# First attention in chunks of 256 queries: values and sums share a bank, and odd chunks take the freed one

## The chip, the core and the metric

The kernel runs on one core of one Trainium2 chip. The metric is the device time of one execution in microseconds. A core has five engines that run their own instruction streams and wait for each other by semaphores: TensorE (PE in the profile, with its weight loads as PEld), VectorE (DVE), ScalarE (ACT), GpSimd (POOL) and SyncE (SP), which starts transfers.

## What is computed

The input is x[4, 1024, 128]. Two blocks follow one another: a causal attention of 16 heads through a latent of width 32, then a transformer block with a second causal attention (16 heads of width 8) and a mixture of 8 experts. Cut to the part that the change touches:

```python
q = einsum('bld,dhk->blhk', x, Wq)
latent = einsum('bld,dc->blc', x, Wkv_down)          # width 32
k = einsum('blc,chk->blhk', latent, Wk_up)
v = einsum('blc,chk->blhk', latent, Wv_up)
attn = softmax(where(mask, einsum('bqhd,bkhd->bhqk', q, k) / sqrt(64), min), -1)
y = einsum('bhqk,bkhd->bqhd', attn, v)
return einsum('bqhd,hdo->bqo', y, Wout)
```

## The kernel before

Both attentions work in **groups** of four heads of one batch element: 16 groups for the first attention (`FIRST2`), 16 for the second. The first attention works on the 32-wide latent in place of keys and values, with `Wk_up` and `Wv_up` folded into `absorbed_q` and `absorbed_o`. What a group g of the first attention does:

- **queries** (L1066): PE projects the queries of four heads into a tile; DVE splits the tile into a high and a low part (L1448 `q_high`, L1451 `q_low`), SP spreads them over `stack`. Three groups ahead (`RING = 3`).
- **max** (L1076): PE computes scores of a block of 128 queries against all keys that it may see, into one tile of `tile_ps`; DVE reduces them to a maximum per query (L1462). 20 items a group: eight with two heads (up to 512 keys), and, for the longer rows, one head each. They are done for group g+1 while group g is scored. `tile_ps` has two tiles, used in turn by everything that is called a tile here (max, queries, rows, flip, spread, project, qk): the third in a row waits until DVE is through with the first.
- **score** (`score`, L1106): one unit is one head's scores of one block of 128 keys against one chunk of queries, transposed (keys on partitions). It goes to a bank of `score_ps`; ACT takes the exponential into `probs` (`exponential`, L914), and the bank is free again. Two banks serve the first attention; the third, `sum_ps`, holds its sums.
- A **quad** is the four heads of one (chunk, key block). `probs` has room for three quads. Where the block lies on the diagonal, POOL zeroes the triangle (L699).
- **values** and **sums** (L1123, L1132): the quad's `probs` against `latent_rows` and against ones. Four heads go to four strips of 32 columns of the array and run at the same time. Each head's product is two fp32 instructions, so a quad is eight instructions of each kind.
- **drain** (ACT, L917): at a chunk's end the sums go to `sum_inv` and the values to `attended`. `sum_inv` is one buffer, so a drain waits for the flip of the chunk before. **flip** (PE transposes `sum_inv`, DVE takes the reciprocal, L1484), POOL widens it, **spread** (PE transposes back, DVE multiplies `attended`).

A chunk is 512 queries. Chunk 0 has four quads of 512, 384, 256 and 128 columns (only the queries that may see the keys), chunk 1 has eight: four of 512, then 512, 384, 256 and 128 columns. A score matmul is never narrower than 256 columns; its exponential is as narrow as the quad.

Between the batches a chain of other work (`project`, norms, `h`, `qkv`, rotation, `qk`) prepares the second attention, threaded between the steps of the first.

The order on every engine is written when the program is built, by `Plan`: a list scheduler with its own costs that picks, step by step, what PE can begin soonest, with a rank where several could. `place_score`, `place_values` and `choices` hold the rules: a score needs a free place in `probs`, the first values of a chunk need the drain of the chunk before (`chunk_at`, and `pe.wait_ge(chunk_free, chunk)` on the engine), and a drain must wait for the flip before it:

```python
    def may_drain(self):
        _, g, c = self.drains[0]
        return self.flips >= CHUNKS * g + c
```

## Time and profile before

| | us |
|---|---|
| median of three runs | 1813.81 (1812.33 to 1817.2) |
| the profiled execution, its own time | 1810.96 |
| its span, first to last instruction | 1809.2 |
| first attention, first to last sums matmul | about 122 to 922 |

The page that the profiler leaves gives each engine's busy time and its share of the span. In the slices each digit is a fortieth of the span in tenths. The first attention fills roughly the first half, the second goes on to about 1530, and the experts and the last norm follow. PE is the engine with the highest share in both attentions. A PE row's time is modelled and includes the pipeline's depth, so the cost of an instruction in a stream is read from the distance of two starts, not from its length.

### The profile page before, as it was taken

Reading aid. Unit: us, or ns where it says so; the run is one execution under the profiler, and the core shown is the slowest. Engines: PE = TensorE matmul, PEld = TensorE weight load, DVE = VectorE, ACT = ScalarE, POOL = GpSimd, SP = SyncE. Lnnn points to the kernel's source line nnn. Section 1 sums busy time; section 2 is a strip of 40 time slices with the busy share of each in tenths; the row PEclk is TensorE's granted clock in tenths of the full one; section 3 lists DMA queues with packets and bytes.
Section 4 is the critical chain, followed back from the end, with each engine's and each line's share of the span. In section 5 each row is a group of like instructions: output and inputs, shape, how many; then the busy total and the mean of one; then the engine's idle time right before and its main releaser. Section 6 shows DMA issues by size and latency. Waiting matters only on the chain. (4 is left out here: it accounts for less than half of the span.)

```text
span 1809.2 us, 28224 instructions
## 1 busy us (share of the span) xinstructions
PE 1561.8 (86%) x9809; PEld 900.5 (50%) x9809; DVE 1170.5 (65%) x3512; ACT 817.9 (45%) x1857; POOL 358.2 (20%) x469
## 2 busy tenths in 40 slices
PE   4789999999999999999999998999999999439930
PEld 3444554545454445555455555554555554328820
DVE  3674666758568566776667878787878873413326
ACT  1125455354435445354554654565544637013312
POOL 1001111012111211013220131122114104035532
PEclk9769999999999999999998998899988989569975
DMA  3311111112112021210111124011101000014441
GB/s 82 70 36 33 31 37 34 25 36 82 36 37 48 2 83 36 48 37 33 53 24 31 35 107 166 19 31 31 26 15 49 20 2 13 21 39 125 118 106 47
DMA packets 69416, 86.18 MB, mean 48 GB/s; under 512 B 12955, under 2 KB 54954, under 8 KB 68761
## 3 DMA queue, kind: packets, MB, share of 16 engines
q1 hardware_dynamic: 65176, 79.07, 16.6%
q0 software_dynamic: 4096, 5.30, 0.9%
q8 instruction: 78, 1.28, 0.3%
q14 instruction: 66, 0.53, 0.1%
HBM read 31.72 MB, written 29.43 MB: 34 GB/s over the span
## 5 line engine op out<-in xcount | busy, mean ns | idle before, releaser
L1462 DVE CUSTOM_DVE_ANT_0 tile_ps<-tile_ps,late_key 128x128 f32<-128x128 f32 (+7 forms) x1024 | 757.5, 782 | 307.2 <-PE tile_ps L1087 302.5
L914 ACT ACTIVATE probs<-score_ps 128x512 f32<-128x512 f32 (+3 forms) x1536 | 671.6, 494 | 613.8 <-PE score_ps L1106 602.5
L699 POOL TENSOR_SCALAR_AFFINE_SELECT probs<-probs 128x512 f32<-128x512 f32 x256 | 166.2, 650 | 976.5 <-ACT probs L914 976.2
L1106 PE MATMUL score_ps<-stack,latent 98*128 98x512 f32 (+2 forms) x768 | 268.5, 403 | 23.9 <-ACT probs L914 17.1
L1087 PE MATMUL tile_ps<-stack,q_all 96*128 96x512 f32 (+2 forms) x768 | 241.8, 406 | 19.2 <-DVE max_of L1462 18.0
L1087 PE MATMUL tile_ps<-latent,stack 96*128 96x512 f32 (+2 forms) x768 | 231.4, 394 | 13.9 <-DVE max_of L1462 9.2
L1106 PE MATMUL score_ps<-q_all,stack 104*128 104x512 f32 (+2 forms) x768 | 233.7, 389 | 2.4 <-ACT probs L914 2.1
L1087 PEld LDWEIGHTS tile_ps<-stack,q_all 96*128 96x128 f32 x768 | 134.2, 206 | 138.5 <-DVE max_of L1462 92.3
L1106 PEld LDWEIGHTS score_ps<-stack,latent 98*128 98x128 f32 x768 | 136.6, 189 | 133.4 <-ACT probs L914 68.5
L1087 PEld LDWEIGHTS tile_ps<-latent,stack 96*128 96x128 f32 x768 | 125.5, 198 | 119.6 <-DVE max_of L1462 89.2
L1106 PEld LDWEIGHTS score_ps<-q_all,stack 104*128 104x128 f32 x768 | 138.7, 200 | 78.3 <-ACT probs L914 56.0
L1123 PE MATMUL value_ps<-probs,latent_rows 128*32 128x512 f32 (+3 forms) x1536 | 164.5, 500 | 3.0 <-ACT attended L875 0.8
L1123 PE MATMUL value_ps<-probs,x_rows 128*9 128x512 f32 (+3 forms) x1536 | 161.8, 493 | 2.9 <-POOL probs L699 1.9
L1132 PE MATMUL score_ps<-probs,ones 128*32 128x512 f32 (+3 forms) x1536 | 159.1, 486 | 0.0
L1462 DVE DVE_READ_ACCUMULATOR2_ANT max_of<- 128x1 f32 x1024 | 145.9, 142 | 0.0
L1132 PEld LDWEIGHTS score_ps<-probs,ones 128*32 128x32 f32 x1536 | 49.4, 110 | 76.0 <-issue 70.5
L720 POOL DMA_INDIRECT token_out<-expert_out,out_at x64 | 62.5, 977 | 78.4 <-DVE expert_out L1716 60.5
L668 POOL DMA_INDIRECT slots_in<-late x64 | 62.9, 982 | 66.0 <-issue 66.0
L976 ACT ACTIVATE hidden<-score_ps,b 128x512 f32<-128x512 f32 x64 | 43.5, 687 | 66.2 <-PE score_ps L1280 66.0
L703 POOL COPY wide_inv<-turn_inv 128x512 f32<-128x512 f32 x32 | 20.5, 640 | 261.2 <-DVE turn_inv L1484 261.2
L1290 PE MATMUL tile_ps<-w,hidden 128*128 128x128 f32 x512 | 59.6, 275 | 0.0
L1280 PE MATMUL score_ps<-expert_in_t,w_parts 128*128 128x512 f32 x192 | 54.3, 419 | 6.0 <-DVE expert_in_t L1699 2.7
(164 smaller groups left out, 1214.7 us busy)
## 6 DMA issues: line engine op xcount, KB each, us to landing
stack<-q_high SPq DMA_DIRECT2D x128, 128.0 KB
stack<-q_low SPq DMA_DIRECT2D x64, 128.0 KB
q_all<-q_scratch SPq DMA_DIRECT2D x48, 128.0 KB
stack<-k_scratch SPq DMA_DIRECT2D x192, 32.0 KB
expert_in<-slots_in SPq DMA_DIRECT2D x8, 516.0 KB, 5.7
q_scratch<-products SPq DMA_DIRECT2D x8, 512.0 KB, 3.1
slots_in<-attended SPq DMA_DIRECT2D x2, 2048.0 KB, 10.7
token_out<-attended SPq DMA_DIRECT2D x2, 2048.0 KB, 18.6
```

What stands on the lines that cost most here:

```text
L668: pool.indirect_dma_start(out=slots_in, out_offset=bass.IndirectOffsetOnAxis(ap=put_at[:, k, m:m + 1], axis=0), in_=h2_rows[:, m, :], in_o ...
L699: pool.affine_select(out=part, in_=part, compare_op=ALU.is_ge, fill=0.0, base=0, pattern=[[0, GROUP], [1, P]], channel_multiplier=-1).then ...
L720: pool.indirect_dma_start(out=token_out, out_offset=bass.IndirectOffsetOnAxis(ap=out_at[:, e, m:m + 1], axis=0), in_=expert_out[:, e % 2, ...
L914: act.activation(probs[:, GROUP * (quad % PROBS) + h, off:], score_ps[:, s.bank, off:], ACT.Exp, scale=KDIM ** -0.5 if s.g < FIRST2 else H ...
L976: act.activation(hidden[:, c, f, :], score_ps[:, unit % 2, :], ACT.Gelu, bias=b1[:, e, f:f + 1]).then_inc(hid_done, 1)
L1087: last = pe.matmul(tile[:, col:col + wide], queries_of(s.g, h, STACK, slice(P * qb, P * (qb + 1))), keys_of(s.g, h, STACK, slice(k0, k0 + ...
L1106: pe.matmul(bank_at(s)[:, start:], keys_of(s.g, h, ROWS2, slice(P * kb, P * (kb + 1))), queries_of(s.g, h, ROWS2, slice(BANK * c + start, ...
L1123: last = pe.matmul(value_ps[LATENT * h:LATENT * h + (LATENT if s.g < FIRST2 else HD2 + 1), off:], v, probs[:, GROUP * (quad % PROBS) + h, ...
L1132: last = pe.matmul(sum_ps[LATENT * h:LATENT * (h + 1), off:], ones[:, 0:LATENT], probs[:, GROUP * ((QUADS * s.g + s.what) % PROBS) + h, off:],
L1280: mm = pe.matmul(score_ps[:, unit % 2, :], w1_parts[:, e % 2, low_w, P * f:P * (f + 1)], expert_in_t[:, e % 2, low_x, BANK * c:BANK * (c + ...
L1290: last = pe.matmul(tile_ps[:, 1, BANK * c + P * m:BANK * c + P * (m + 1)], hidden[:, c, f, P * m:P * (m + 1)], w2[:, e % 2, f, :], start=f ...
L1462: ins = dve.tensor_tensor_reduce(row, row, late_key[:, SEQ - keys:], 1.0, MASKED, ALU.add, ALU.max, max_of[:, h, qb:qb + 1])
```

## The change

In the first attention alone, a chunk is now 256 queries (`HALF`), four to the group (`PIECES`). A quad is now a chunk against **two** key blocks: the pair fills one score bank of 512 columns, and always in full. A group has 10 quads (1 + 2 + 3 + 4) in place of 12. A score unit is two matmuls of 256 columns, its exponential is always 512 columns. Values and sums are issued for each key block apart, 256 columns wide, or 128 for the second block of the diagonal quad. Values take the left half of a bank, sums the right half, so one bank holds a chunk; even chunks take `value_ps`, odd chunks the bank that was `sum_ps`. The first values of a chunk then wait for the drain of the chunk before the last, not of the last. A drain copies 256 + 256 columns. Both halves of `sum_inv` are filled by two drains, and one flip follows as before. The diagonal quad needs two masks, one for each key block. `attended` gets a fifth place (`KEPT`), so that the next batch's first group need not wait for the projection of the batch before. The number of score banks stays two until the first attention is over. The second attention's tiling is the same as before.

```diff
-QUAD_LIST = [(c, kb, off) for c in range(CHUNKS) for kb, off in key_blocks(c)]
+QUADS1 = [(c, p) for c in range(PIECES) for p in range(c + 1)]
+QUADS2 = [(c, kb, off) for c in range(CHUNKS) for kb, off in key_blocks(c)]
...
+def turn_no(g, c):
+    return CHUNKS * g + (c * CHUNKS // PIECES if g < FIRST2 else c)
+
+def halves_of(q):
+    c, p = QUADS1[q]
+    return [(2 * p, 0, 0), (2 * p + 1, P if p == c else 0, HALF)]
...
     def may_drain(self):
         _, g, c = self.drains[0]
-        return self.flips >= CHUNKS * g + c
+        return self.flips >= turn_no(g, c)
...
         if first:
-            self.special.append((at, "flip", g, c))
+            if c % 2:
+                self.special.append((at, "flip", g, c // 2))
...
-            held = g % GROUPS == 0 and 0 < g < FIRST2 and q == CB - 1 and ("project", g // GROUPS - 1, 1) not in self.passed
-            if kb == 0:
+            held = KEPT <= g < FIRST2 and q == 0 and ("project", (g - KEPT) // GROUPS, 1) not in self.passed
+            if first:
                 while self.drains and self.may_drain():
                     self.drain()
-                held = bool(self.drains)
-                ready = max(ready, self.chunk_at)
+                seen = chunk_no(g, c) - (1 if g < FIRST2 else 0)
+                held = held or len(self.drained) < seen
+                ready = max([ready] + self.drained[max(0, seen - 1):seen])
...
+        def value_bank(g, c):
+            return score_ps[:, 2, :] if g < FIRST2 and c % 2 else value_ps
...
                 if g < FIRST2:
-                    copy(sum_inv[:], sum_ps)
-                    copy(attended[:, g % GROUPS, BANK * c:BANK * (c + 1)], value_ps[:]).then_inc(chunk_free, 1)
+                    copy(sum_inv[:, HALF * (c % 2):HALF * (c % 2 + 1)], value_bank(g, c)[:, HALF:])
+                    copy(attended[:, g % KEPT, HALF * c:HALF * (c + 1)], value_bank(g, c)[:, 0:HALF]).then_inc(chunk_free, 1)
...
+                if s.g < FIRST2:
+                    bank, c = bank_at(s), QUADS1[q][0]
+                    for kb, _, col in halves_of(q):
+                        last = pe.matmul(bank[:, col:col + HALF], keys_of(s.g, h, ROWS1, slice(P * kb, P * (kb + 1))),
+                                         queries_of(s.g, h, ROWS1, slice(HALF * c, HALF * (c + 1))), start=True, stop=True)
+                    last.then_inc(scores_ready, 1)
+                    return
...
-                if kb == 0 and chunk:
-                    pe.wait_ge(chunk_free, chunk)
+                if first and chunk_no(s.g, c) > 1:
+                    pe.wait_ge(chunk_free, chunk_no(s.g, c) - (1 if s.g < FIRST2 else 0))
...
+                for kb, off, col in halves_of(s.what):
+                    for h in range(GROUP):
+                        last = pe.matmul(value_bank(s.g, QUADS1[s.what][0])[LATENT * h:LATENT * (h + 1), HALF + off:], ones[:, 0:LATENT],
+                                         probs[:, at + h, col + off:col + HALF], start=False, stop=True, skip_group_check=True)
```

Since `Plan` picks anew, the change also moves instructions. On PE, the place where a group's queries are projected (here, before, the queries of group 9 amid the scores of group 7; `absorbed_q` names them, `sum_inv` the flip, L1087 the max items):

```order
L1106 MATMUL score_ps<-stack,latent 128x384 x2
L1072 MATMUL tile_ps<-xn_t,absorbed_q 128x512 x2
L1106 MATMUL score_ps<-stack,latent 128x256 x2
L1142 MATMUL tile_ps<-ident,sum_inv 128x128 x4
L1123 MATMUL value_ps<-probs,latent_rows 32x384 x4
L1132 MATMUL score_ps<-probs,ones 32x384 x4
L1106 MATMUL score_ps<-stack,latent 128x256 x2
L1087 MATMUL tile_ps<-latent,stack 128x512 x2
```

The same place of the changed kernel, for another group (L1118 queries, L1199 flip, L1133 max, L1153 score, L1176 values, L1190 sums):

```order
L1133 MATMUL tile_ps<-latent,stack 128x384
L1118 MATMUL tile_ps<-xn_t,absorbed_q 128x512 x2
L1199 MATMUL tile_ps<-ident,sum_inv 128x128 x4
L1133 MATMUL tile_ps<-latent,stack 128x512 x4
L1176 MATMUL value_ps<-probs,latent_rows 32x256 x8
L1190 MATMUL value_ps<-probs,ones 32x256 x8
L1133 MATMUL tile_ps<-latent,stack 128x512 x2
L1153 MATMUL score_ps<-stack,latent 128x256 x4
```

Before, the next tile but one behind the queries is the max item in the last row, with two score units, the flip, a quad of values and sums and two more score units ahead of it. Now that tile is the max item directly behind the flip. This form stands at eight of the groups (queries of groups 3, 4, 5, 6, 9, 10, 13 and 14); at two more (8 and 12) two score units lie between as well; at 7, 11 and 15 a quad of values and sums does.

On PE, the end of a group, where no max items are left to stand between the scores. Before:

```order
L1106 MATMUL score_ps<-stack,latent 128x256
L1123 MATMUL value_ps<-probs,latent_rows 32x384 x4
L1132 MATMUL score_ps<-probs,ones 32x384 x4
L1106 MATMUL score_ps<-stack,latent 128x256 x5
L1087 MATMUL tile_ps<-latent,stack 128x256 x4
```

and after, where `x8` is four score units in a row and `x6` three:

```order
L1190 MATMUL score_ps<-probs,ones 32x256 x8
L1153 MATMUL score_ps<-stack,latent 128x256 x6
L1176 MATMUL score_ps<-probs,latent_rows 32x256 x8
L1190 MATMUL score_ps<-probs,ones 32x256 x8
L1153 MATMUL score_ps<-stack,latent 128x256 x8
```

Counted over the first attention, a score unit stood directly behind another 379 times before (147 times both 512 columns wide, 72 times one of the two 384, 151 times both narrower, 9 times a narrow one and then 512) and does so 289 times now. From the second quad of the second attention on, the steps of the plan are the same as before, one for one.

## Rows read from the trace of the kernel before

**Rows 1.** The page: busy us (share of the span) xinstructions

```profile
PE 1561.8 (86%) x9809; PEld 900.5 (50%) x9809; DVE 1170.5 (65%) x3512; ACT 817.9 (45%) x1857; POOL 358.2 (20%) x469
```

**Rows 2.** Stretches: length, busy PE, PEld, DVE, ACT, POOL (xinstructions), granted clock, DMA

```profile
50.00:922.00 872.00, 819.99 (x5382) 433.85 (x5381) 577.10 (x1585) 403.90 (x921) 123.24 (x182) 0.97 0.17 41
...
460.19:505.83 45.64, 44.54 (x311) 23.06 (x310) 29.08 (x73) 23.33 (x53) 6.20 (x10) 1.00 0.17 37
```

**Rows 3.** Groups by shape, all the run: xcount | busy us, mean ns | idle before

```profile
L1106 PE MATMUL score_ps<-stack,latent 98*128 98x512 f32 x384 | 148.7, 435 | 4.4 <-ACT probs L914 1.6 <-ACT h_t L933 1.2
...
L1106 PE MATMUL score_ps<-stack,latent 98*128 98x256 f32 x256 | 76.8, 360 | 16.0 <-ACT probs L914 13.0 <-ACT x_rows L875 3.0
```

**Rows 4.** PE in order of time, group 7: start us, us, instructions merged

```profile
459.72 0.64 PE L1087 MATMUL tile_ps<-latent,stack 96*128 96x256 f32 x4
460.19 0.62 PE L1106 MATMUL score_ps<-stack,latent 98*128 98x512 f32 x2
460.75 0.64 PE L1123 MATMUL value_ps<-probs,latent_rows 128*32 128x256 f32 x8
461.20 0.61 PE L1132 MATMUL score_ps<-probs,ones 128*32 128x256 f32 x8
461.75 0.74 PE L1087 MATMUL tile_ps<-latent,stack 96*128 96x256 f32 x4
462.33 0.63 PE L1106 MATMUL score_ps<-stack,latent 98*128 98x512 f32 x2
...
491.30 0.63 PE L1106 MATMUL score_ps<-stack,latent 98*128 98x512 f32 x2
491.77 0.63 PE L1087 MATMUL tile_ps<-latent,stack 96*128 96x512 f32 x2
492.39 0.99 PE L1106 MATMUL score_ps<-stack,latent 98*128 98x512 f32 x2
493.21 0.63 PE L1087 MATMUL tile_ps<-latent,stack 96*128 96x512 f32 x2
...
499.01 1.06 PE L1123 MATMUL value_ps<-probs,latent_rows 128*32 128x512 f32 x8
499.89 1.04 PE L1132 MATMUL score_ps<-probs,ones 128*32 128x512 f32 x8
500.87 0.50 PE L1106 MATMUL score_ps<-stack,latent 98*128 98x256 f32 x2
...
504.38 0.55 PE L1106 MATMUL score_ps<-stack,latent 98*128 98x256 f32 x2 [0.36 <-ACT probs L914]
505.13 0.39 PE L1106 MATMUL score_ps<-stack,latent 98*128 98x256 f32 x1 [0.20 <-ACT probs L914]
```

**Rows 5.** PE around the queries projected in group 7, in order of time

```profile
467.66 1.88 PE L1072 MATMUL tile_ps<-xn_t,absorbed_q 128*128 128x512 f32 x4
...
472.11 0.73 PE L1087 MATMUL tile_ps<-latent,stack 96*128 96x512 f32 x2
```

**Rows 6.** DVE at the same place, in order of time

```profile
469.57 1.22 DVE L1448 CAST q_high<-tile_ps 128x1024 fp32r<-128x1024 f32 x1 [0.52 <-PE tile_ps L1072]
470.83 1.22 DVE L1451 TENSOR_TENSOR q_low<-tile_ps,q_high 128x1024 fp32r<-128x1024 f32 x1
471.98 0.25 DVE L1484 RECIPROCAL turn_inv<-tile_ps 128x16 f32<-128x16 f32 x1
```

**Rows 7.** ACT in order of time, exponentials of 512 columns back to back

```profile
496.92 2.01 ACT L914 ACTIVATE probs<-score_ps 128x512 f32<-128x512 f32 x4 [2.15 <-PE score_ps L1106]
```

**Rows 8.** ACT and POOL by shape, 110 to 922 us: xcount | busy us, mean ns

```profile
L914 ACT ACTIVATE probs<-score_ps 128x128 f32<-128x128 f32 x128 | 31.0, 275 | 25.6 <-PE score_ps L1106 25.5
...
L699 POOL TENSOR_SCALAR_AFFINE_SELECT probs<-probs 128x512 f32<-128x512 f32 x128 | 84.1, 657 | 533.0 <-ACT probs L914 533.0
```

**Rows 9.** Waits of PE, whole run: us in total, times, longest

```profile
PE tile_ps L1087 <- DVE q_low L1451: 3.4, 2, 2.3
...
PE value_ps L1123 <- ACT attended L875: 0.8, 2, 0.4
```

More of the change, by code:

```diff
@@ L1126, in values @@
-                if s.g >= FIRST2:
-                    last.then_inc(quad_done, 1)
-            def sums(s):
-                c, kb, off = QUAD_LIST[s.what]
-                for h in range(GROUP):
-                    last = pe.matmul(sum_ps[LATENT * h:LATENT * (h + 1), off:], ones[:, 0:LATENT],
-                                     probs[:, GROUP * ((QUADS * s.g + s.what) % PROBS) + h, off:],
+                if s.g < FIRST2:
+                    for kb, off, col in halves_of(s.what):
+                        for h in range(GROUP):
+                            pe.matmul(value_bank(s.g, c)[LATENT * h:LATENT * (h + 1), off:HALF], latent_rows[:, SB * (s.g // GROUPS) + kb, :],
+                                      probs[:, at + h, col + off:col + HALF], start=kb == 0, stop=True, skip_group_check=True)
+                    return
@@ L1134, in sums @@
+                _, kb, off = QUADS2[s.what]
+                for h in range(GROUP):
+                    v = v_tokens[:, SB * ((s.g - FIRST2) // GROUPS) + kb, GROUP * (s.g % GROUPS) + h, :]
+                    last = pe.matmul(value_ps[LATENT * h:LATENT * h + HD2 + 1, off:], v, probs[:, at + h, off:],
                                      start=kb == 0, stop=True, skip_group_check=True)
                 last.then_inc(quad_done, 1)
+            def sums(s):
+                at = GROUP * (quad_no(s.g, s.what) % PROBS)
+                for kb, off, col in halves_of(s.what):
+                    for h in range(GROUP):
+                        last = pe.matmul(value_bank(s.g, QUADS1[s.what][0])[LATENT * h:LATENT * (h + 1), HALF + off:], ones[:, 0:LATENT],
+                                         probs[:, at + h, col + off:col + HALF], start=False, stop=True, skip_group_check=True)
+                last.then_inc(quad_done, 1)
@@ L1487, in spread @@
                 tile = tile_at(s)
[L1488 removed]
+                part = attended[:, s.g % KEPT, BANK * s.what:BANK * (s.what + 1)]
                 dve.tensor_tensor(part, tile[:, 0:BANK], part, ALU.mult).then_inc(tile_done, 1)
```

129 lines of the change are left out of this document (69 added, 60 removed).

## The prediction, made before the changed kernel ran

> **What bounds the kernel now.** I read the page first: PE is busy 86% of the span, DVE 65%, ACT 45% [rows 1]. Then I cut the span by stretches [rows 2]: in the first attention PE is busy 820 of 872 us, DVE 577, ACT 404, POOL 123, at a granted clock of 0.97; in one group of it (group 7, 45.64 us) PE is busy 44.5 at a clock of 1.00. So the first attention is PE's: what the change costs or gives must show in PE's own stream, as instructions or as gaps between them. The rest of the run (887 us from 922 on) is planned the same as before from the second quad on, and I leave it at its time. The busy time hides the gaps, though, because a PE row includes the pipeline. I therefore read starts [rows 4]: four matmuls of 256 columns take 0.47 us from 459.72 to 460.19, 0.119 each by the third digit that the rounding allows; two of 512 take 0.47 from 491.30 to 491.77, 0.233 each. A gap is what a distance has beyond these.
>
> **The drain is not what PE waits for.** The change's most visible part is that values no longer wait for the last drain. PE's wait for `attended` is 0.8 us in two places of the whole run [rows 9]. That is all that can be had directly. An indirect gain is an order freer for the planner, and I read that from the order.
>
> **More matmul work: +10 us in scores.** A group had 24 units of 512, 8 of 384 (which I put at 0.176, between the two measured ones) and 16 of 256 columns: 5.59 + 1.41 + 1.90 = 8.90 us. Now it has 40 units of two matmuls of 256: 80 x 0.119 = 9.52. Times 16 groups: +9.8 us.
>
> **Values and sums: +7 us.** One kind of a quad takes 0.88 us at 512 columns (499.01 to 499.89), 0.455 at 256 (460.75 to 461.20, 0.45) [rows 4]; by a straight line 0.67 at 384 and 0.24 at 128. The columns of a group stay 4608 a head. Six quads of 512 become twelve halves, 5.28 to 5.46; the eight diagonal ones, 2.73, become 2.78. +0.23 a group and kind, twice, times 16: +7.4 us. The 512 and more extra instructions are paid here and above, so small because starts follow the columns.
>
> **Fewer changes between the two kinds of work: -10 us.** The sums before another kind take 0.98 (499.89 to 500.87) where the values before them take 0.88: 0.10 to leave the strips. Four matmuls right behind sums take 0.58 (461.75 to 462.33) and not 0.47: another 0.11. Two scores ahead of values take 0.56 (460.19 to 460.75) and not 0.47: 0.09 to enter. 0.30 a quad, two quads fewer, 16 groups: -9.6 us.
>
> **Queries: +20 us.** This is the term on which my sign rests. Before, the queries' four instructions start at 467.66 and end about 1.72 later; DVE splits them from 469.57 to 472.05, 1.22 + 1.22 us [rows 5, 6]. The max item that takes the queries' tile next starts at 472.11: PE has filled the split with scores, the flip and a quad of values and sums, and loses about 0.2. Now the flip is the only work between, 0.45 us. The end of the queries to the start of DVE is 0.2 (469.38 to 469.57), the split 2.48, the release 0.05: 2.73 less 0.45 is 2.3 us in which PE stands. Nothing can pass it: the max item stands next in PE's stream, no score is left (three quads fill `probs`), and the values behind it need a drain that waits for the flip, which DVE takes only after the split. Eight groups have this form, two have two score units more (0.47) between, 1.8 each: 18.4 + 3.6 = 22 us, less 10 x 0.2 that such places lose now: +20. That such a wait can be seen whole: the longest wait of a max item for `q_low` is 2.3 us, once in this run [rows 9]. Bounds: +14, if PE and DVE would otherwise have waited later for what is made up meanwhile, and +22.
>
> **Waits for a score bank: -15 us.** A bank is free 1.09 us after its score began: of the two scores from 491.30 on, the first has given its bank to the one at 492.39 [rows 4]; back to back, exponentials start 0.47 apart ((2.01 - 0.60) / 3) [rows 7]. Two narrow scores in a row lose most: 504.38 to 505.13 is 0.75 for 0.24 of work, 0.26 a unit [rows 4]. The page's grouping agrees in kind, 16.0 us idle ahead of 256 units of 256 columns against 4.4 ahead of 384 of 512 [rows 3]; it shows only what exceeds the pipeline. Of two wide ones in a row, from 492.39 to 493.21 is 0.82 for 0.47, 0.18 a unit, and many such pairs lose nothing; I take 0.10. With the counts of the order, before: 151 x 0.26 + 72 x 0.18 + 147 x 0.10 = 67 us. After: 289, all wide. As 215 runs of two (0.13 each), 20 of four, where the third waits 1.09 - 0.47 = 0.6 and the fourth 0.25, and 7 of three: 28 + 17 + 4 = 49 us. -18, of which I take -15, because the fours lie together at the ends of groups. Bounds: -38 (all 289 at 0.10) and +5 (all at 0.25).
>
> **DVE's tiles: +8 us.** A group's 28 reductions and the rest take DVE 29.1 of 45.6 us [rows 2]. The plan now packs 20 of a group's items ahead of the queries into some 19 us of PE work, where they had about 25, and DVE needs about as long for them as PE. About half a microsecond a group; between 0 and +16.
>
> **Masks and drains: +3 us.** A diagonal quad is complete two masks of 0.66 after its last exponential, not one, so 0.66 later, in 64 quads instead of 128 [rows 8]. In 26 of the 64, less than 1.9 us of work lie between the last score and the values, where about 2.3 are needed; before, most had an exponential of 0.28 and one mask. 0 to +10. A drain is two copies as wide as an exponential of 512 columns, 1.2 us of ACT, twice a group; now it is four pairs of half the width, some 0.8 each on the line from 0.28 us at 128 columns [rows 8] to 0.60 at 512 [rows 7]. ACT is idle half the group, and the two banks for values let PE go on meanwhile: nothing, or +5 if they stood in the way of exponentials.
>
> **The sum.** 9.8 + 7.4 - 9.6 + 20 - 15 + 8 + 3 = +23.6 us. On the profiled execution's own time, 1810.96, that is 1834.6. The median of the runs shown is 2.8 us above this one; I forecast 1836. A measurement of this kernel tells about 0.3%, 5.4 us, from no change.
>
> **A rule to weigh.** ACT is not saturated in a group (23.3 of 45.6 us) and yet its exponentials hold up scores [rows 2, 9]; the narrow ones are the ones with the gaps, because the matmuls before them are short as well [rows 3]. The Trainium skill, "Perfetto Trace Analysis", section "Optimizing Scalar/DVE Operations", says that where ACT isn't saturated but causes bubbles on other engines, breaking up instructions may let work finish sooner. This change does the opposite: 128 to 384 columns become 512. By my reading of the rows the bank term is -15; by the rule it would be above zero.
>
> **The rivals.**
>
> *Slower by more.* By this mechanism the wide exponentials make the banks late everywhere: with every score directly behind another at 0.25 us the bank term is +5, and the ends of groups, where quads 6 to 9 now run with no max items between, add waits for the values. 9.8 + 7.4 - 9.6 + 22 + 5 + 12 + 5 = +52, 1863. For it: the runs of three and four at each group's end. Against it: wide pairs amid other work lose little now. 0.18 for 1850 and above.
>
> *Faster.* While PE stands for the queries, ACT empties its banks and DVE its tiles, so the later waits shrink, and the wide units lose only 0.10 each: 7.6 in work, -38 in banks, +14 for the queries, nothing for tiles and masks: -16, 1795. It decides if the bank waits fall by more than 28 us. For it: 151 narrow adjacencies vanish. Against it: nothing in the order shortens the 2.3 us. 0.13 for faster.
>
> *Nothing to be seen.* The terms cancel, with the banks at -30: 0.09 for within 0.3%.
>
> My forecast, 1820 to 1850, has 0.60. Its own range is that. In all: faster 0.13, same 0.09, slower 0.78. The range of 8 in 10 is 1806 to 1862.
>
> **What the changed profile would show.** Busy and time from 922 on as before, 887 us, later by the loss. In the first attention 640 exponentials of 512 columns and no narrower ones, 1280 score matmuls of 256. About ten waits of a max item for `q_low`, close to 2 us each, some 20 us in all, where there were two. If that row stays at 3 us, my sign is wrong. Waits of scores for exponentials near the present ones or below; if they reach 30 us the worse case holds. A steady group at 47 us, not 45.6. The prediction would fail above all if the standing for the queries were made up by gaps that go elsewhere, since I add the waits as if they were independent.

## The result and the profile after

| us | before | after |
|---|---|---|
| median of the runs taken together | 1814.32 (1812.33 to 1817.2, 4) | 1842.13 (1839.02 to 1844.26, 4) |
| span of the profiled execution | 1809.2 | 1837.3 |
| mean granted clock in it | 0.922 | 0.904 |
| first attention, first to last sums matmul | 799.0 (122.5 to 921.5) | 827.2 (121.5 to 948.7) |
| of it at a granted clock of 0.50 | 0.2 | 41.0 |
| from there to the end | 887.7 | 888.6 |

The change makes the kernel 1.5% slower, ratio 1.0151 [1.0129, 1.0172]. The whole loss, 28.2 us, lies in the first attention. The time at 0.50 is a sum over the trace's clock records; the stretch of the first attention is counted from the start of its first sums matmul to the start of its last. Of the 68 us more at 0.50 in the whole execution, 41 lie there; 24 lie ahead of it, and it begins no later for them. One execution of e1, below, took 2211.05 us at a mean granted clock of 0.632, and it is left out of every figure here.

The page of the changed kernel, busy us (share of the span) xinstructions, answers to [rows 1]:

```profile
PE 1577.8 (86%) x12369; PEld 1025.5 (56%) x12369; DVE 1170.2 (64%) x3512; ACT 840.2 (46%) x1793; POOL 352.7 (19%) x469
```

PE has 16 us more of busy time and 28 us more of span, at the same share. Busy time alone finds only part of the loss; the waits show more. PE's waits in the changed kernel, whole run (us in total, times, longest), answer to [rows 9]:

```profile
PE tile_ps L1133 <- DVE max_of L1518: 27.8, 64, 1.1
PE tile_ps L1133 <- DVE q_low L1507: 23.7, 12, 2.1
...
PE score_ps L1153 <- ACT probs L960: 14.8, 41, 0.5
```

and the same view of PE's waits in the kernel before:

```profile
PE tile_ps L1087 <- DVE max_of L1462: 27.2, 63, 1.1
PE score_ps L1106 <- ACT probs L914: 19.3, 73, 0.5
```

The wait for `q_low` went from 3.4 us to 23.7. In the stretch of the first attention itself it was nothing and is now ten waits, 19.9 us: eight of 2.14 and, for the queries of groups 8 and 12, one of 1.18 and one of 1.56. The wait of the max items for DVE did not move, and the scores' wait for exponentials fell by 4.5 us. How one place looks, PE in order of time (start us, us, instructions, idle before), which answers to [rows 5]:

```profile
230.01 1.98 PE L1118 MATMUL tile_ps<-xn_t,absorbed_q 128*128 128x512 f32 x4 [0.20 <-DVE max_of L1518]
231.83 0.60 PE L1199 MATMUL tile_ps<-ident,sum_inv 128*128 128x128 f32 x4
234.57 1.20 PE L1133 MATMUL tile_ps<-latent,stack 96*128 96x512 f32 x4 [2.14 <-DVE q_low L1507]
235.71 1.91 PE L1176 MATMUL value_ps<-probs,latent_rows 128*32 128x256 f32 x16
237.38 1.95 PE L1190 MATMUL value_ps<-probs,ones 128*32 128x256 f32 x16
239.25 0.73 PE L1133 MATMUL tile_ps<-latent,stack 96*128 96x512 f32 x2
```

The same place of another group of the changed kernel, PE in order of time:

```profile
494.69 1.98 PE L1118 MATMUL tile_ps<-xn_t,absorbed_q 128*128 128x512 f32 x4 [0.20 <-DVE max_of L1518]
496.51 0.60 PE L1199 MATMUL tile_ps<-ident,sum_inv 128*128 128x128 f32 x4
499.25 1.20 PE L1133 MATMUL tile_ps<-latent,stack 96*128 96x512 f32 x4 [2.14 <-DVE q_low L1507]
500.37 1.07 PE L1176 MATMUL value_ps<-probs,latent_rows 128*32 128x256 f32 x16
```

PE stands 2.14 us in both, and DVE splits meanwhile. DVE of the changed kernel at the first place, which answers to [rows 6]:

```profile
232.03 1.23 DVE L1504 CAST q_high<-tile_ps 128x1024 fp32r<-128x1024 f32 x1 [0.87 <-PE tile_ps L1118]
233.29 1.23 DVE L1507 TENSOR_TENSOR q_low<-tile_ps,q_high 128x1024 fp32r<-128x1024 f32 x1
```

The split ends at 234.5 and the max item begins at 234.57. But look at the quad of values behind. It begins at 235.71 and the sums at 237.38, 1.67 us later, where at 500.37 it takes 0.89 (the sums there begin at 501.26). It is the clock. Stretches of the changed kernel (length; busy PE, PEld, DVE, ACT, POOL; granted clock; DMA share, GB/s):

```profile
235.80:239.20 3.40, 3.40 (x32) 1.35 (x32) 2.17 (x4) 0.19 (x1) 0.00 (x0) 0.50 0.94 204
...
500.40:503.80 3.40, 3.40 (x41) 2.06 (x40) 2.89 (x5) 0.76 (x2) 0.00 (x0) 1.00 0.98 211
...
421.50:430.30 8.80, 6.00 (x27) 3.61 (x25) 6.40 (x13) 2.26 (x6) 4.66 (x6) 1.00 0.08 16
430.30:437.20 6.90, 6.90 (x46) 4.89 (x46) 5.67 (x11) 2.82 (x5) 1.48 (x3) 0.51 0.93 205
```

Behind the standing at 234.57 PE runs at 0.50, the lower of its two levels (1.2 and not 2.4 GHz), for 3.41 us. Behind the one at 499.25 it doesn't; DMA is as busy there, so DMA isn't what tells them apart. A half clock costs nearly half of its stretch: 1.67 for 0.89, and 1.87 for 0.98 in the sums. The 41.0 us are eight stretches. Four (13.7 us) lie right behind a standing of 2.14 us, of which there are eight. Four (27.3 us) lie in the middle of the three batches, where 13.7, 14.9 and 17.8 us pass in the trace between a quad's sums and the next score (before: under 4 us there); there PE waits in small pieces. Two of these four also come behind the two shorter standings, so this trace alone doesn't part the two; e1 does. In the first of the middles the clock is full until 430.3 and halved behind it. The lack of scores alone does not do it: the kernel before has 11.5 us without scores or values at 318.7 to 330.2, where PE projects the output (L1160), PE is busy 9.37 of the 10.00 us from 320.5 on, and the clock stays at 1.00. What PE of the changed kernel did before the one at 430.34, in order of time:

```profile
420.98 1.26 PE L1133 MATMUL tile_ps<-latent,stack 96*128 96x512 f32 x4
423.03 0.30 PE L1140 MATMUL tile_ps<-ident,max_parts 128*128 128x128 f32 x1 [0.78 <-DVE max_of L1518]
423.85 0.62 PE L1133 MATMUL tile_ps<-latent,stack 96*128 96x512 f32 x2 [0.52 <-DVE max_of L1518]
...
426.83 0.74 PE L1153 MATMUL score_ps<-stack,latent 98*128 98x256 f32 x4 [0.21 <-DMA stack<-max_rows]
428.76 0.62 PE L1133 MATMUL tile_ps<-latent,stack 96*128 96x512 f32 x2 [1.18 <-DVE q_low L1507]
```

A group in steady state takes 49.1 us (groups 1, 7 and 11, from first score to first score) and 50.8 with a half-clocked stretch in it (2 and 3), where group 7 took 45.6 [rows 2].

The accounts of the first attention: +20.3 from `q_low`; at most +20.4 from the clock (half of 40.8); +7.6 from matmul work, if the prediction's first three terms are right; -4.5 from the scores' waits. That is 43.8, and 28.2 was measured. So some 16 us more came back in places that no wait row names. Why the prediction came out near is therefore not yet clear from the two traces, and the experiments were made for it.

### The profile page after: what moved, and what is told of

Read it like the earlier page. It is cut to its first block and busy times, and to the rows that moved or that the text cites. A ratio compares the mean times of both kernels' runs of the same rounds, so it can differ in the third digit from the quotient of the medians.

```text
span 1837.3 us, 33246 instructions
## 1 busy us (share of the span) xinstructions
PE 1577.8 (86%) x12369; PEld 1025.5 (56%) x12369; DVE 1170.2 (64%) x3512; ACT 840.2 (46%) x1793; POOL 352.7 (19%) x469
## 5 line engine op out<-in xcount | busy, mean ns | idle before, releaser
L960 ACT ACTIVATE probs<-score_ps 128x512 f32<-128x512 f32 (+3 forms) x1408 | 679.9, 541 | 603.1 <-PE score_ps L1153 350.9
L745 POOL TENSOR_SCALAR_AFFINE_SELECT probs<-probs 128x512 f32<-128x512 f32 x256 | 159.9, 637 | 1076.9 <-ACT probs L960 1076.7
L1153 PE MATMUL score_ps<-stack,latent 98*128 98x256 f32 x1280 | 262.8, 310 | 17.6 <-ACT probs L960 14.8
L1133 PE MATMUL tile_ps<-latent,stack 96*128 96x512 f32 (+2 forms) x768 | 236.7, 403 | 33.6 <-DVE q_low L1507 23.7
L1133 PE MATMUL tile_ps<-stack,q_all 96*128 96x512 f32 (+2 forms) x768 | 242.4, 407 | 19.7 <-DVE max_of L1518 18.8
L1153 PEld LDWEIGHTS score_ps<-stack,latent 98*128 98x128 f32 x1280 | 195.1, 192 | 94.1 <-ACT probs L960 52.2
L1133 PEld LDWEIGHTS tile_ps<-stack,q_all 96*128 96x128 f32 x768 | 134.9, 207 | 134.7 <-DVE max_of L1518 87.2
L1133 PEld LDWEIGHTS tile_ps<-latent,stack 96*128 96x128 f32 x768 | 125.9, 203 | 93.4 <-DVE max_of L1518 38.5
L1176 PE MATMUL score_ps<-probs,latent_rows 128*32 128x256 f32 (+1 forms) x1536 | 96.0, 367 | 0.8 <-POOL probs L745 0.8
L1190 PE MATMUL score_ps<-probs,ones 128*32 128x256 f32 (+1 forms) x1536 | 93.6, 361 | 0.0
L766 POOL DMA_INDIRECT token_out<-expert_out,out_at x64 | 63.2, 987 | 78.2 <-DVE expert_out L1772 60.3
L921 ACT ACTIVATE sum_inv<-value_ps 128x256 f32<-128x256 f32 (+1 forms) x64 | 31.7, 496 | 84.8 <-DVE turn_inv L1540 46.5
L1176 PE MATMUL value_ps<-probs,latent_rows 128*32 128x256 f32 (+1 forms) x1024 | 66.1, 378 | 0.0
L1190 PEld LDWEIGHTS score_ps<-probs,ones 128*32 128x32 f32 x1536 | 49.3, 110 | 27.5
L1190 PE MATMUL value_ps<-probs,ones 128*32 128x256 f32 (+1 forms) x1024 | 64.4, 371 | 0.0
```

Of the source, the lines that this page charges most:

```text
L745: pool.affine_select(out=part, in_=part, compare_op=ALU.is_ge, fill=0.0, base=0, pattern=[[0, GROUP], [1, P]], channel_multiplier=-1).then ...
L766: pool.indirect_dma_start(out=token_out, out_offset=bass.IndirectOffsetOnAxis(ap=out_at[:, e, m:m + 1], axis=0), in_=expert_out[:, e % 2, ...
L960: act.activation(probs[:, GROUP * (quad % PROBS) + h, off:], score_ps[:, s.bank, off:], ACT.Exp, scale=KDIM ** -0.5 if s.g < FIRST2 else H ...
L1133: last = pe.matmul(tile[:, col:col + wide], queries_of(s.g, h, STACK, slice(P * qb, P * (qb + 1))), keys_of(s.g, h, STACK, slice(k0, k0 + ...
L1153: last = pe.matmul(bank[:, col:col + HALF], keys_of(s.g, h, ROWS1, slice(P * kb, P * (kb + 1))), queries_of(s.g, h, ROWS1, slice(HALF * c, ...
L1176: pe.matmul(value_bank(s.g, c)[LATENT * h:LATENT * (h + 1), off:HALF], latent_rows[:, SB * (s.g // GROUPS) + kb, :], probs[:, at + h, col ...
```

## The experiments

All ratios are to the kernel before, run beside each of them on the same chip. The experiments were run in three sessions on three chips, in which the kernel before had medians of 1811.99 (e1 to e4), 1811.96 (e5 to e8) and 1810.55 (e9 to e12). Where two changed kernels are compared, it is by their ratios or by their profiled stretches; a stretch is that of one execution each. The theory: PE stands for the split of the queries, and the new places without scores bring half clock; the tiling in itself is not slower. The rival: the tiling is slower (more instructions, wide exponentials, late banks), and the standing only shows where the lateness is collected.

**e1: queries only where values are ready behind them.** The planner may not pick queries while it has no quad of values to put behind.

```diff
+            if kind == "queries" and g > 2 and not any(f[2] == "values" for f in found):
+                continue
```

> The changed kernel with one condition more in the plan: queries of group 3 and up are only offered where a quad of values could run as well, so that a quad stands between them and the max item that takes their tile next; the engines' work is the same. Theory (the loss is PE standing for the split of the queries): the waits of max items for q_low fall from 23.7 us to about 3, and the time falls by about 20 us, from 1842 to 1822, ratio to the kernel before about 1.004. Rival (the two-microsecond waits only gather what DVE and ACT would hold PE up for anyway): q_low falls as well, but waits for max_of and for exponentials grow by as much, and the time falls by less than 8 us, ratio above 1.011.

Measured: 1823.08 (five executions), ratio 1.0063 [1.0043, 1.0084], by the ratios 16 us less than the change, where 20 was expected. The first attention takes 807.2 (-20.0), with 27.8 us of half clock (-13.2). PE's waits, 50 to 955 us:

```profile
PE tile_ps L1135 <- DVE max_of L1520: 18.2, 52, 0.8
PE score_ps L1155 <- ACT probs L962: 11.2, 33, 0.5
PE tile_ps L1135 <- DVE q_low L1509: 4.0, 2, 2.2
```

`q_low` gives back 19.7 us and the clock up to 6.6; some 6 are lost again, and the row of the max items shows where: from 110 us on it is 14.2 us, for 5.7 in the changed kernel. The standing is a cost of its own: it isn't merely where lateness is collected. Without it the kernel is still 0.6% slower than before. Nearly all of the 27.8 us at half clock that are left, 27.3, lie in the batch middles, where no wait for `q_low` is left: in the 8.8 us ahead of the first of them (411.0 to 419.8) PE is busy 7.12 us, with waits of 0.17 to 0.53 for DVE. So the middles halve the clock without a long standing.

**e2: the standing put into the kernel before.** In the same eight groups (3, 4, 5, 6, 9, 10, 13, 14) PE waits behind the queries until DVE has split them. Nothing else is changed.

```diff
+                if s.g in (3, 4, 5, 6, 9, 10, 13, 14):
+                    pe.wait_ge(tile_done, s.tile + 1)
```

> The kernel before, in which PE, behind the queries of groups 3, 4, 5, 6, 9, 10, 13 and 14, waits until DVE has split them (2.7 us from the end of the queries): the same standing, without the new tiling. Theory (a wait there is paid in full, since PE has no slack): 8 x 2.7 = 21 us less what is lost there now (1.6), +20 us, ratio 1.011. Rival (later waits shrink by what DVE and ACT catch up meanwhile): +10 us or less, ratio below 1.006.

Measured: 1843.79, ratio 1.0175 [1.0153, 1.0196], +32; both expectations were too low. PE's waits in this kernel:

```profile
PE score_ps L1108 <- DVE q_low L1453: 20.6, 8, 2.6
```

Eight waits, of up to 2.6 us. PE at one of them, in order of time:

```profile
173.75 0.68 PE L1108 MATMUL score_ps<-stack,latent 98*128 98x256 f32 x2 [2.57 <-DVE q_low L1453]
174.23 1.05 PE L1144 MATMUL tile_ps<-ident,sum_inv 128*128 128x128 f32 x4
175.21 1.51 PE L1125 MATMUL value_ps<-probs,latent_rows 128*32 128x384 f32 x8
176.49 1.24 PE L1134 MATMUL score_ps<-probs,ones 128*32 128x384 f32 x8
```

and the stretches of the same kernel ahead of the standing's end, behind it and after (columns as above):

```profile
170.00:173.90 3.90, 1.33 (x4) 0.34 (x3) 3.15 (x5) 0.19 (x1) 0.64 (x1) 1.00 0.00 0
173.90:177.30 3.40, 3.40 (x22) 1.58 (x22) 0.26 (x1) 0.66 (x2) 0.61 (x1) 0.50 0.38 81
177.40:181.00 3.60, 3.45 (x18) 2.20 (x14) 2.18 (x6) 1.97 (x7) 1.23 (x2) 1.00 0.96 211
```

The clock is 1.00 up to the standing's end and 0.50 for 3.41 us behind it; four of the eight places have this. 20.6 us of standing and half of 13.7 us of half clock make 27.5, and the first attention is 27.4 us longer (826.4). So this kernel's accounts close, and a standing of 2.6 us costs 3.4 on average. The two profiled executions, 1838.49 and 1810.96, are 27.5 apart, all of it in the first attention; the medians are 31.8 apart, and where the other 4 us lie no kept trace can tell. The Trainium skill, "TensorE: Matmul & The Clock Gate", section "Part 1: The HAM clock gate", says that the clock follows how busy the array has been of late; the rows agree in the four places with a fall, as it comes right behind a stretch in which PE was busy 1.33 of 3.90 us; four equal standings have none. Ahead of the first attention, where the program is the same, this execution has 34 us more of half clock (81.9 for 47.6) and yet starts the first sums only 0.9 us later; why stays open.

**e8: useless work in place of the standing.** On the kernel with one value bank (e3, below), three matmuls whose product nobody reads go behind the flip at eight places.

```diff
+                if s.what == 1 and s.g in (0, 1, 2, 3, 6, 7, 10, 11):
+                    for wide in (BANK, BANK, HALF):
+                        pe.matmul(score_ps[:, 2, 0:wide], absorbed_q[:, 0:P], ..., start=True, stop=True)
```

> The run with one value bank (1835.7) with three useless matmuls put behind the flip at the eight bare places, into the bank that is free there: 2.15 us of PE work in place of the standing for the queries; the output does not use them. Theory (the clock falls because PE stands): the 2.1 us waits vanish from the trace with no time gained by that, but the half clocks behind them (13.7 us in four places) go too, so the useless work makes it faster by about 7 us: 1829, ratio 1.009. Rival (the clock does not follow what PE does there): the same time or slower, 1836 to 1840.

Measured: 1829.89, ratio 1.0099 [1.008, 1.0118], against 1.0123 [1.0102, 1.0144] for the same kernel without the three. That is 4 us by the ratios, with intervals that overlap; the profiled first attention takes 813.6 us for 819.4. PE at one of the places:

```profile
170.14 1.98 PE L1118 MATMUL tile_ps<-xn_t,absorbed_q 128*128 128x512 f32 x4 [0.48 <-DVE max_of L1521]
171.96 0.60 PE L1199 MATMUL tile_ps<-ident,sum_inv 128*128 128x128 f32 x4
172.40 2.31 PE L1203 MATMUL score_ps<-xn_t,absorbed_q 128*128 128x512 f32 x6
174.70 0.96 PE L1133 MATMUL tile_ps<-latent,stack 96*128 96x512 f32 x4
175.62 1.07 PE L1176 MATMUL value_ps<-probs,latent_rows 128*32 128x256 f32 x16
```

The values then begin at 175.62, 3.66 us after the flip, where they began 3.88 after it in the changed kernel (231.83 to 235.71). The place is no shorter to speak of, but no half clock follows any of the filled places: 20.5 us of it are left, all in the batch middles, for 34.1. Half of the 13.6 us is 6.8; the first attention is 5.8 shorter. That the clock falls because PE stands is shown by this; the price is about 6 us by one execution of each kernel. A part of it need not be the clock: behind a standing without a fall, the four max matmuls take 1.12 us (499.25 to 500.37), behind the useless ones 0.92.

**e3: one value bank.** Everything of the change but its second bank for values and sums.

```diff
-                seen = chunk_no(g, c) - (1 if g < FIRST2 else 0)
+                seen = chunk_no(g, c)
...
-            return score_ps[:, 2, :] if g < FIRST2 and c % 2 else value_ps
+            return value_ps
...
-                if first and chunk_no(s.g, c) > 1:
-                    pe.wait_ge(chunk_free, chunk_no(s.g, c) - (1 if s.g < FIRST2 else 0))
+                if first and chunk_no(s.g, c):
+                    pe.wait_ge(chunk_free, chunk_no(s.g, c))
```

> The changed kernel without the second bank for values and sums: all chunks use value_ps, and the first values of a chunk wait for the drain of the chunk before; two score banks as in the changed kernel, the freed bank stays empty. It keeps the 256-query chunks. Theory (the drain is not what PE waits for, so the second bank gives little): 0 to +10 us against the changed kernel, 1842 to 1852, ratio 1.015 to 1.021. Rival (the second bank is what pays for the extra matmuls): +20 us or more, four drains a group at about 1 us of standing in 16 groups would be up to 64 us; ratio above 1.026.

Measured: 1835.7, ratio 1.0123 [1.0102, 1.0144]: by the ratios 5 us less than the change, with intervals that overlap, where 0 to 10 more was expected. The scores' waits are 10.0 us (26 times). The second bank brings nothing here; whether the planner's order without it is truly a little better wasn't settled.

**e4: the freed bank for scores instead.** The same as e3 with three score banks from the start (the line of the plan; the bank's other uses follow it).

```diff
-        return min(range(3 if self.sums_gone else 2), key=lambda k: self.bank_free[k])
+        return min(range(3), key=lambda k: self.bank_free[k])
```

> The changed kernel with the freed bank as a third score bank instead: one bank for values and sums (as in the run with one value bank), three for scores from the start. Theory: the waits of scores for exponentials (14.8 us seen idle, by the starts about 50) mostly go, -30 us against the changed kernel; the plan keeps the bare place behind the queries (11 groups by its order), so q_low stays at 20 us or more. About 1815 to 1822, ratio 1.000 to 1.005. Rival (the standing for the queries binds alone, banks do not matter): within 6 us of the changed kernel, ratio 1.012 or more.

Measured: 1843.81, ratio 1.0173 [1.0156, 1.0191]. The bank waits leave the first rows of the waits, and the first attention takes 795.8, 31.4 less than in the change, as the theory had it, though `q_low` stays at 20.9 us and 47.8 us run at half clock. But behind it all comes back: from the last sums to the 100th score of the second attention it is 101 us (80 with two banks), and from there to its last score 552 (538 in the change) with 105 us at half clock (79). My expectation missed there. Why isn't shown; e12 has the same three banks and takes 82 and 531.

What two banks for scores cost can be estimated from e3 and e4. Without half of their half-clocked time (34.1 and 47.8) their first attentions are 802 and 772 us: some 30 us, of which the wait rows of e3 name 10.0. The order changes with the bank, so it isn't the banks' price alone, but the named waits seem to show only a part of that price.

**e5: the stretches without scores.** `rows` (the step in which PE turns a group's maxima into rows, L1140, before which its scores can't begin) goes ahead of everything when it can.

```diff
-            found.append((max(ready, tile), 1.5, "special", k))
+            found.append((max(ready, tile), -1 if kind == "rows" else 1.5, "special", k))
```

> The changed kernel with one rank in the plan changed: rows (the step that lets a group's scores begin) goes ahead of everything. That shortens the stretch of PE work without scores in the middle of each batch from 16.5 to 5 us, by the order; the bare place behind the queries stays at the same eight groups. Second theory, from the traces so far: PE's granted clock halves where PE has stood or been thinly used; 27 us of half clock lie in those three stretches and 14 us behind the queries. It expects the 27 us to go and the waits for q_low to stay at 20 to 24 us: -13 us, 1842 to 1829, ratio 1.009. Rival (half clocks follow only the standing for the queries, the stretches cost nothing): same time as the changed kernel, within 4 us.

Measured: 1820.17, ratio 1.0041 [1.0026, 1.0056], 9 us below what was expected. The first attention takes 811.3, 15.9 less than in the change. In the batch middles no stretch without scores is longer than 5.1 us now. The half clock falls from 41.0 us to 20.5, of which 17.1 are behind five of the eight long standings. These stay, 2.14 us each; the two shorter ones, 1.18 and 1.56, shrink to 0.29. Half of 20.5 is 10 and the shorter standings give 2 of the 15.9; the rest wasn't taken apart. The kernel is still 0.4% slower than before.

**e6 and e9: both edits**, those of e1 and e5, to the change and, as a control, to the kernel before (where the rule on queries changes nothing in the order).

> The changed kernel with both plan edits: queries only where values could run, rows first. If the losses are the standing and the half clocks, both go: 1824.5 less 13 is 1811, ratio 0.998 to 1.001, half-clock time in the first attention below 7 us. Rival (the extra matmul work and the wider exponentials are a real loss, 10 us or more): ratio 1.005 or more even with both.

> The kernel before with the same two plan edits (rows first; queries only where values could run, which changes nothing in its order). If the edits only mend what the new tiling's plan broke, the kernel before stays as it is: its q_low wait is 3.4 us and it has no half clock in the first attention; ratio 0.997 to 1.003. If they are good for any tiling, it falls by 10 us or more, and the 20 us by which the mended changed kernel beats the kernel before are not the tiling's.

Measured: with the change 1792.16, ratio 0.9906 [0.9884, 0.9928], below the 0.998 to 1.001 that was expected; with the kernel before 1806.57, ratio 0.9981 [0.9967, 0.9996]. The stretch from the first to the last sums in one row (columns as above), of the change with both edits:

```profile
118.00:907.00 789.00, 757.87 (x7768) 514.63 (x7762) 534.84 (x1437) 415.02 (x839) 119.72 (x181) 1.00 0.17 41
```

and of the change:

```profile
121.50:948.70 827.20, 776.47 (x7763) 523.65 (x7758) 525.76 (x1433) 415.76 (x841) 116.50 (x181) 0.98 0.16 39
```

The same work in 38 us less, and PE's busy time falls by 19 us with the same number of instructions: that is the clock, 0.1 us at half now for 41.0 (half of which is 20). PE's waits in the kernel with both edits, 118 to 910 us:

```profile
PE score_ps L1155 <- ACT probs L962: 9.3, 29, 0.5
PE tile_ps L1135 <- DVE max_of L1520: 7.3, 19, 0.5
```

So the new tiling, in an order in which PE stands for the queries for 2.5 us in all and doesn't run at half clock, takes 788.7 us where the old one takes 799.0, and 799.3 with the same edits. The rival's first part, that the tiling is slower in itself, falls. By the ratios e6 is 17 us below the kernel before and the control 3. The tiling's share is the 10.3 in the first attention. The rest lies outside it: the first sums start 4.2 us earlier in e6 and 5.0 in the control, and from the last sums to the end they take 6.3 and 1.7 us less.

**e7: both edits with one value bank.**

> The same with one bank for values and sums in place of two. Theory (the second value bank gives nothing, since PE does not wait for drains): within 5 us of the run before it, either way. Rival (with the other losses gone, the drains show): +10 us or more.

Measured: 1789.85, ratio 0.9872 [0.9852, 0.9892], first attention 784.0. It has the lowest time of this study, 1.3% below the kernel before and 2.8% below the change; its interval overlaps that of e6. The scores' waits are 4.6 us, and values wait 2.6 us for `attended`, eight times: what the second bank saves is that small.

**e12: both edits with three score banks.**

> Both plan edits and the freed bank as a third score bank, one bank for values and sums. The waits for exponentials (9.6 us seen with two score banks) go; but the order has stretches of 8.8, 8.8 and 17 us without scores in the batches' middles and 3 us at most group ends, which by the second theory cost half clocks. Expected 1785 to 1800, no better than the run with one value bank and two score banks (1790). Rival (banks are what is left to win): below 1780.

Measured: 1793.83, ratio 0.9915 [0.9894, 0.9936]. No bank waits, but 15.3 us of max items for DVE's tiles (5.9 with two banks), 10.7 of the flip, and 51.2 us of half clock. The first attention takes 787.9, where e7 with two banks and 3.7 us of half clock takes 784.0. Without half of the half-clocked time that is 762 for 782, an estimate: here too the third bank is worth some 20 us, and the clock takes it back. PE's named waits move to the next thing that DVE is late with.

**e10: the narrower matmuls alone**, in the kernel before: every first-attention instruction of 512 columns (scores, values and sums) as two of 256. The scores' part of the edit (values and sums alike):

```diff
+                if s.g < FIRST2 and off == 0:
+                    for col in (0, 2 * P):
+                        last = pe.matmul(bank[:, col:col + 2 * P], keys_of(...), queries_of(...), start=True, stop=True)
```

> The kernel before with the extra instructions of the change alone: every 512-column matmul of the first attention's scores, values and sums is issued as two of 256 (384 more score matmuls, 1536 more instructions for values and sums), all else the same. By the distances of starts: 384 x 0.005 + 2 x 96 x 0.03 = 8 us, ratio 1.004. Rival (each further matmul costs its own weight load, about 0.03 to 0.1 us): 15 us or more for the scores alone, ratio above 1.009.

Measured: 1815.13, ratio 1.0027 [1.0014, 1.004], +4.9, where 8 was expected; the profiled first attention takes 801.2 for 799.0. From 512 to 256 columns the time of an instruction nearly halves.

**e11: the wider exponentials alone**, in the kernel before: all of 512 columns.

```diff
+                if s.g < FIRST2:
+                    off = 0
```

> The kernel before with every exponential of the first attention 512 columns wide, as in the change (the extra columns are stale and nobody reads them). ACT works 5 us more a group, of which it has 22 idle. Theory (a score waits for its bank, and the narrow quads are where it waits): the bank loop of the narrow ones grows from about 0.75 to 1.09 us per two units, some 220 adjacencies by 0.1 to 0.2 us: +20 to +40 us, ratio 1.011 to 1.022. Rival (ACT is off the path, its width does not matter): under 6 us.

Measured: 1877.85, ratio 1.0378 [1.0351, 1.0405], +68; expected were 20 to 40. PE's waits in this kernel, 110 to 990 us:

```profile
PE score_ps L1108 <- ACT probs L916: 23.9, 70, 0.6
```

They were 17.1 in the kernel before over the same work. PE where narrow scores follow each other, in order of time:

```profile
483.83 0.50 PE L1108 MATMUL score_ps<-stack,latent 98*128 98x256 f32 x2
484.90 0.87 PE L1108 MATMUL score_ps<-stack,latent 98*128 98x256 f32 x2 [0.57 <-ACT probs L916]
485.97 0.39 PE L1108 MATMUL score_ps<-stack,latent 98*128 98x256 f32 x1 [0.20 <-ACT probs L916]
```

Two scores of 256 columns take 0.24 of work and 1.07 of time (483.83 to 484.90, 484.90 to 485.97), as banks come free at ACT's pace. The first attention takes 859.3, 60.3 more than before, with 66.7 us of half clock, some 33 lost; the 27 left are inside what was expected, which had no term for the clock. The first attention of this kernel as one stretch (columns as above):

```profile
122.00:990.00 868.00, 816.06 (x5254) 417.96 (x5252) 533.58 (x1452) 479.18 (x918) 125.08 (x187) 0.96 0.15 38
```

ACT is busy 479 of 868 us, and yet its wide instructions cost PE. The rule of the Trainium skill, "Perfetto Trace Analysis", section "Optimizing Scalar/DVE Operations", is on breaking up instructions of an engine that isn't saturated but makes others wait. This run agrees with its premise; it added columns and split nothing, so the remedy itself was not tried. In the change the same width meets two matmuls to each exponential. PE of the changed kernel at the end of a group, where four score units follow each other:

```profile
515.50 0.74 PE L1153 MATMUL score_ps<-stack,latent 98*128 98x256 f32 x4
516.70 0.99 PE L1153 MATMUL score_ps<-stack,latent 98*128 98x256 f32 x4 [0.45 <-ACT probs L960]
```

Two units take 1.20 us there for 0.47 of work, so the width costs there as well. But the scores' named waits over the first attention are 14.8 us for 17.1 before: the change as a whole didn't make them longer.

## Why the prediction was right, and where it missed

**The standing for the queries: right in place and size.** +20 was forecast, about ten waits near 2 us. The whole run has 12 of up to 2.1, 20.3 us more than before; the ten of the first attention take 19.9 us. The eight bare places were put at 2.3; by the starts it is that (231.83 to 234.57, less 0.45), and the profile names 2.14 of it. The two with score units between were put at 1.8, and there 1.18 and 1.56 are named. Taking the standing away gave 16 us (e1), putting it into the kernel before cost 32 (e2).

**What the prediction left out: the clock.** It took the first attention at full clock, as the kernel before has it, and costed a standing by its length. 41 us ran at 0.50, at most 20 lost: about 7 behind the standings (e8: 5.8) and about 14 in the batch middles. I had looked at the places of queries and at the ends of groups, and not at the batch middles, where the order shows the long stretch without scores too.

**The terms of banks, tiles and masks: too dear, together by some 13 to 16 us.** They stood at -15, +8 and +3, -4 in all. What was measured less the standing, the clock and the work, 28.2 - 20.3 - 20 - 7.6, is -20. A second way leads near: e6 has 2.5 us of the standing and no half clock and takes 10.3 us less than before, and less 7.6 of work that is -18, though its order is another. The work may be too dear itself: the splits, put at 8 for e10, cost 4.9, and with 3 less of work the three terms come to -17. All of this is inside the bank term's own bound of -38. The tiles' +8 was hardly a loss: within the first attention the max items wait 5.7 us for 4.8. The bank term has a slip as well: a wide pair is priced at 0.10 before and at 0.13 after, and with 0.10 in both it is -24 and not -18. How much belongs to which of the terms can't be told, as the kind changes (-9.6) and the masks were not tried alone.

So the two misses, +20 of clock and some -16 of the rest, nearly cancel, and the time came out at 1842 for 1836 (the prediction's own sum on the median of the runs shown, 1813.81 + 23.6, is 1837). The closeness of the number is luck. The sign was forecast from the standing alone, and that is only in part why it came out. The measured loss has two legs: without the standing the kernel is still slower, 1.0063 (e1), without the long middles too, 1.0041 (e5), and only without both is it faster (e6). The prediction had one of the two.

**The rule that was weighed** would have put the bank term above zero. The scores' waits fell from 17.1 to 14.8 us and the remainder is negative, so for the change as a whole it did not come out; at the ends of groups wide exponentials do hold up scores (above).

**The steady group:** 49.1 us and not 47, 50.8 with a half clock in it. At the batches' edges the second group takes 62.4 to 66.5 us for 55.3, and the third gives most of it back, 44.8 and 39.2 for 50.3 and 48.4.

**The rest:** 888.6 us from the last sums on for 887.7, as forecast. The rival "slower by more" is refuted in its reason, as scores wait less and not more. "Faster" was right that these terms would give more than -4; it had the standing at +14 and no clock, and e6, nearly without either, is faster.

**Open:** why the clock falls behind four of eight like standings in the change, in e2 and in e3 (five of eight in e5) and not behind the others, and why the stretch ahead of the first attention has between 44 and 84 us of half clock in kernels that are alike there. Nor was it tried whether a split of the queries in two halves, with the tile given back after the first, would do as well as the planner's rule.

## What to carry to other kernels

A planner that gets a new tiling packs other work together: read in its order what stands between a producer on PE and the next user of the tile, and compare with what the other engine needs. A standing of two microseconds of the bounding engine costs more than its length when the clock halves behind it; look at the granted clock of the stretch behind it before costing it. The same goes for stretches in which that engine works in small pieces. A change that loses may be a good tiling with a bad order, so mend the order before judging: two lines of rules turned +1.5% into -0.9%, and -1.3% without the second bank that the change was named after.

## What the runs showed of the chip

- Behind a standing of 2.14 to 2.58 us the granted clock was 0.50 for 3.41 us in 17 of 32 places (four of eight in the change, in e2 and in e3, five of eight in e5), and in none of the eight where the same time was filled with useless matmuls (e8); that first attention was 5.8 us shorter.
- No long standing is needed: in e1, 27.3 us at 0.50 lie in the three batch middles, the first behind 8.8 us in which PE was busy 7.12 with waits of 0.53 at most. The 10 us of dense projection matmuls of the kernel before, busy 9.37, have none.
- At 0.50, a quad pair of values in four strips takes 1.67 us for 0.89, its sums 1.87 for 0.98.
- Scores of one 256-column matmul, each with an exponential of 512, follow one another at 0.53 us for 0.12 of work (e11). With two matmuls to each, two units at the end of a group of the change take 1.20 us for 0.47 of work.
- A third bank for scores, with the order that comes with it, was worth an estimated 20 to 30 us of the first attention at full clock (e3 and e4, e7 and e12), where the named waits were 10.0 and 4.6 us.
